# Attention part: gates projected turned, sums of squares on TensorE, one scale for clip and variance, decays in the rotation tables

## The chip, the cores and the metric

The program runs on one core of a Trainium2 chip. The metric is the time of one execution in microseconds (us), measured on the device. Engines are called as in the profile: PE (TensorE matmul), PEld (its weight loads), DVE (VectorE), ACT (ScalarE), POOL (GpSimd), SP (SyncE).

## The reference

Input x is 16 batches of 256 tokens of 128 features, float32. Three layers follow one another, each on the layer-normalised x and added to x: a mixture-of-experts feed-forward (weight 0.5), an attention part, and the same feed-forward again. The feed-forward has a shared expert and eight routed ones (top 2). The attention part, which the change touches, is for 16 heads with keys of 8 and values of 16 features:

```python
q = rotate(x @ Wq + bq);  k = rotate((x @ Wk + bk) * 8 ** -0.5)      # rotation by position, sin and cos
v = x @ Wv + bv;  g = x @ Wg + bg
mask[s, t] = exp(decay[h] * (s - t)) for s >= t, else 0;  mask /= sqrt(mask.sum(-1))
qk = (q @ k.T) * mask
qk = qk / clip(abs(qk.sum(-1)), 1)
out = qk @ v                                          # per head
out = (out - mean(out)) / sqrt(var(out) + 1e-5)       # per head, over its 16 features
return (silu(g) * out) @ Wo + bo
```

## The kernel before, in words

The kernel works in three stages: feed-forward layer 0, the attention part (`retention`), feed-forward layer 1. Between them tokens are scattered to expert rows in HBM and read back. Every engine has its own instruction list, written out by hand; `wait_ge` on semaphores sets the order between engines. No planner is involved: within an engine the order of the Python calls is the order of execution.

The attention part runs 16 batches through a software pipeline of 18 passes (`step(b, like)` in `tensor`, `scalar`, `vector` and `gpsimd`). In pass n, `new` work is the projection of batch n, `mid` work is the scores and outputs of batch n-1, and `old` work is the normalisation, gating and output projection of batch n-2. A batch is two chunks of 128 tokens (`c`), and heads go in groups of four (`g`). Projections and scores take three passes each (high and low parts of float32 in fp32r).

The order within a pass, as far as the change touches it:

- PE (L1012 to L1129): key transpose and sums of the denominator (L1030, L1032), heads of chunk 1 turned back (L1008), scores of groups 0 and 1, q projection, values and gates of chunk 0 (L1016 to L1022), scores 2 and 3, k projection, outputs (L984 to L996) four heads at a time in between further scores, the state matmul (L1078), values and gates of chunk 1, heads of chunk 0, outputs of chunk 1 with the gated result's four transposes (L1099) between them, the next x, output projection (L1127).
- DVE (L1298 to L1402): clip of the denominator and key decay (L1305 to L1309), the masks (L1257) as the scores arrive, sums of squares (L1286) and variance (L1292, L1296), rotations (L1265), values and raw gates with bias (L1275, L1279), reciprocal of the clip (L1363) and its square (L1374), normalisation (L1351), gating (L1368), prefix sums of the keys (L1383). Passes 1, 3, 5, 7, 9 and 11 then take the next block of x (`take_rows`, L1235) with its row statistics; even passes from 4 take statistics for layer 1. Then come the low half of the next x (L1244), squares and variance of chunk 0, and the sum into x (L1401). Even passes from 6 also route for layer 1 (`keep_logits` in the middle, L234); passes 8, 12 and 16 choose experts near their end.
- ACT (L1179 to L1223): copies out of PSUM, high halves, spreading of q over heads (L1155), squares (L1177), the copy of the turned gated result (L1211), Silu (L1221).
- POOL (L915 to L954): the power -0.5 (L901), the factor from it and the reciprocal (L922), the residual with bias, low halves of q and keys, q with decay (L938), the product for the denominator (L943), scatters for layer 1.

The next pass's key transpose waits on PE for the low half of x of DVE (`x_split`) and for POOL's product (`sum_terms_done`), which comes after DVE's scan.

## Time and profile before

| | us |
|---|---|
| median of 3 runs | 879.01 |
| lowest, highest | 878.61, 889.05 |
| profiled execution | 883.46 |
| its span, first to last instruction | 881.6 |
| mean granted PE clock (1 is 2.4 GHz) | 0.896 |
| DVE busy in the span | 713.8 |
| PE matmul busy | 726.7 |
| PE weight load busy | 556.2 |
| POOL busy | 534.5 |
| ACT busy | 512.3 |

Busy time adds up what an engine executes; matmuls are pipelined, so PE's busy time is not work at its peak. A granted clock of 0.50 in a row means 1.2 GHz over the whole stretch. In the rows, "idle before" is time in which the engine did nothing ahead of the instruction, with the releaser behind the arrow.

### The profile page before, as it was taken

How to read it: one execution, taken by the hardware profiler on the slowest of the kernel's cores; microseconds unless marked ns; L12 is line 12 of the kernel's file. 1: busy time of each engine (PE TensorE's matmuls, PEld its weight loads, DVE VectorE, ACT ScalarE, POOL GpSimd, SP SyncE). 2: the span in 40 equal slices, each digit the busy share in tenths (PEclk: the TensorE clock that was granted, in tenths of full speed). 3: DMA queues.
4: the chain of work that ended last, by engine and by line, in shares of the span. 5: the costliest groups of instructions: out<-in, count | busy, mean ns of one | idle time of the engine just before them, and what ended most of it. 6: DMA issues, size and time to landing. Idle time of an engine off the chain costs nothing.

```text
span 881.6 us, 16923 instructions
## 1 busy us (share of the span) xinstructions
PE 726.7 (82%) x4344; PEld 556.2 (63%) x4344; DVE 713.8 (81%) x1907; ACT 512.3 (58%) x1106; POOL 534.5 (61%) x551
## 2 busy tenths in 40 slices
PE   3698649999995269899899988999599999999940
PEld 3577438888884246566666656666377788888830
DVE  5888939999994577998888889886679899999925
ACT  2565428988984244454554545543355689898930
POOL 2777712666667326665565887686847037777770
PEclk9998959999998588998996899986689999999975
DMA  9111534655551400000000000000006255555519
GB/s 308 34 53 49 152 106 136 170 162 162 167 156 46 152 17 9 25 2 1 1 2 7 19 14 14 13 19 20 21 31 188 64 147 165 161 164 163 146 48 288
DMA packets 67850, 79.40 MB, mean 90 GB/s; under 512 B 8880, under 2 KB 49968, under 8 KB 67376
## 3 DMA queue, kind: packets, MB, share of 16 engines
q1 hardware_dynamic: 57808, 58.11, 23.6%
q0 software_dynamic: 9984, 20.60, 6.6%
q8 instruction: 27, 0.44, 0.2%
q14 instruction: 31, 0.25, 0.1%
HBM read 56.00 MB, written 28.00 MB: 95 GB/s over the span
## 4 chain that ended last, share of the span: by engine, by line
PE 61%; DVE 15%; issue 8%; POOL 8%; DMA 4%; ACT 2%; SPq 1%; POOLq 0%; DVEq 0%; ACTq 0%
PE m_bank L63 10%; PE m_bank L65 10%; PE m_bank L64 10%; PE r_score L979 7%; PE r_out L993 5%; POOL scattered L324 4%; POOL y_rows L487 3%; PE m_bank L549 2%; DVE r_probs L1257 2%; PE m_bank L540 2%; PE r_v L1127 2%; DMA y_rows<-m_y,number 1%; PE r_turn L1099 1%; PE m_bank L226 1%; DMA last_y<-y_rows 1%
## 5 line engine op out<-in xcount | busy, mean ns | idle before, releaser
L487 POOL DMA_INDIRECT y_rows<-m_y,number x184 | 197.3, 1072 | 59.4 <-issue 58.4
L703 DVE TENSOR_TENSOR m_h_lo<-m_h,m_h_hi 128x512 fp32r<-128x512 f32 x248 | 171.5, 692 | 3.4
L619 ACT ACTIVATE m_h<-m_bank,bias_of 128x512 f32<-128x512 f32 x184 | 128.7, 699 | 40.7 <-PE m_bank L65 35.0
L693 DVE CAST m_h_hi<-m_h 128x512 fp32r<-128x512 f32 x248 | 110.6, 446 | 24.1 <-ACT m_h L619 23.3
L1257 DVE TENSOR_TENSOR r_probs<-r_score,r_mask 128x512 f32<-128x512 f32 x128 | 87.7, 686 | 30.6 <-PE r_score L979 29.5
L901 POOL TENSOR_TENSOR r_o_rstd<-r_o_var,r_power 128x16 f32<-128x16 f32 x32 | 92.8, 2905 | 24.5 <-DVE r_o_var L1296 24.4
L324 POOL DMA_INDIRECT scattered<-late_rows,place x64 | 67.5, 1055 | 27.9 <-issue 18.9
L63 PE MATMUL m_bank<-m_x_hi,m_w_hi 128*128 128x512 f32 x184 | 80.5, 438 | 3.1 <-DVE m_x_lo L660 3.1
L324 POOL DMA_INDIRECT scattered<-rows,place x64 | 66.3, 1037 | 24.6 <-issue 16.2
L993 PE MATMUL r_out<-r_probs,r_values 128*32 128x128 f32 x1024 | 75.9, 298 | 0.0
L619 ACT ACTIVATE m_h<-m_bank,sh_raw 128x512 f32<-128x512 f32 x64 | 44.0, 687 | 50.3 <-PE m_bank L65 50.2
L65 PE MATMUL m_bank<-m_x_hi,m_w_lo 128*128 128x512 f32 x184 | 73.1, 397 | 0.0
L65 PE MATMUL m_bank<-m_h_hi,m_w_lo 128*128 128x512 f32 x184 | 72.8, 396 | 0.0
L64 PE MATMUL m_bank<-m_x_lo,m_w_hi 128*128 128x512 f32 x184 | 72.7, 395 | 0.0
L63 PE MATMUL m_bank<-m_h_hi,m_w_hi 128*128 128x512 f32 x184 | 72.5, 394 | 0.0
L64 PE MATMUL m_bank<-m_h_lo,m_w_hi 128*128 128x512 f32 x184 | 71.7, 389 | 0.0
L675 DVE TENSOR_TENSOR m_w_lo<-m_w_raw,m_w_hi 128x512 fp32r<-128x512 f32 x92 | 62.7, 682 | 0.0
L993 PEld LDWEIGHTS r_out<-r_probs,r_values 128*32 128x32 f32 x1024 | 43.1, 116 | 25.2 <-issue 14.3
L485 POOL TENSOR_TENSOR turn_row<-turn_row 1x1 f32 (+1 forms) x46 | 10.7, 232 | 79.3 <-DVE number L716 78.9
L593 ACT CAST m_w_hi<-m_w_raw 128x512 fp32r<-128x512 f32 x92 | 58.2, 633 | 0.7 <-PE m_bank L65 0.7
L636 ACT ACTIVATE m_y<-m_bank,tail_of 128x128 f32<-128x128 f32 x184 | 52.2, 372 | 10.6 <-issue 9.0
L979 PE MATMUL r_score<-r_spread_hi,r_keys_hi 32*128 32x512 f32 x128 | 35.0, 543 | 15.1 <-DVE r_probs L1257 13.9
(227 smaller groups left out, 1863.1 us busy)
## 6 DMA issues: line engine op xcount, KB each, us to landing
m_unit_rows<-scattered SPq DMA_DIRECT2D x46, 260.0 KB
m_w_raw<-in_experts SPq DMA_DIRECT2D x46, 258.5 KB
m_w_raw<-in_experts SPq DMA_DIRECT2D x46, 256.0 KB, 2.6
scattered<-in_padding SPq DMA_DIRECT2D x16, 260.0 KB, 4.3
y_in<-y_rows SPq DMA_DIRECT2D x16, 256.0 KB, 4.5
last_y<-y_rows SPq DMA_DIRECT2D x8, 512.0 KB, 7.5
y_rows<-m_y,number POOLq DMA_INDIRECT x184
x<-in_x SPq DMA_DIRECT2D x4, 512.0 KB, 5.7
```

The costliest lines, as they stand in the source:

```text
L63: pe.matmul(out, w_hi, x_hi, start=start, stop=False)
L64: pe.matmul(out, w_hi, x_lo, start=False, stop=False)
L65: return pe.matmul(out, w_lo, x_hi, start=False, stop=stop)
L324: pool.indirect_dma_start(self.scattered, bass.IndirectOffsetOnAxis(ap=self.r["place"][c][:, tile:tile + 1], axis=0), self.rows[k][c][:, j ...
L487: pool.indirect_dma_start(y_rows, bass.IndirectOffsetOnAxis(ap=number[p][:, j:j + 1], axis=0), c["y"][p][:, j, :], None).then_inc(s[f"y_se ...
L619: act.activation(c["h"][:, k, :], up_bank[k][:, :], ACT.Gelu_apprx_tanh, bias=bias).then_inc(s["gelu_done"], 1)
L693: dve.tensor_copy(c["h_hi"][:, p, k, :], c["h"][:, k, :]).then_inc(s["h_high"], 1)
L703: dve.tensor_tensor(c["h_lo"][:, p, k, :], c["h"][:, k, :], c["h_hi"][:, p, k, :].bitcast(F32), ALU.subtract).then_inc(s["h_split"], 1)
L901: pool.tensor_tensor(o_rstd[:, cols], o_var[:, cols], power[:, cols], ALU.pow).then_inc(s["rstd_done"], 1)
L979: last = pe.matmul(score_bank[h % 2][:, :, :], keys_part[q][rows, cols], spread_part[q][rows, :, cols], start=k == 0, stop=k == 2)
L993: last = pe.matmul(out_bank[c][quad:quad + 32, half, :], values[q][:, c, h // 2, h % 2, :], probs[:, c, h, :], start=c == 0 and h % 2 == 0 ...
L1257: dve.tensor_tensor(probs[:, c, 4 * g:4 * g + 4, :], score_bank[g % 2][:, :, :], mask[:, 4 * g:4 * g + 4, :], ALU.mult).then_inc(s["masked ...
```

## The change

- The gates are projected turned: features on partitions, tokens along the row, six matmuls for the batch ahead of the values (`gates`). ACT applies Silu with the bias as it reads PSUM, ahead of the high half of q; DVE no longer adds the gate bias. The gating moves behind the transposes: DVE multiplies the four transposed blocks by the gates as it takes them out of PSUM, in place of ACT's copy.
- The values of both chunks are projected together later in the pass and copied by one DVE operation.
- ACT squares the outputs from PSUM, still turned; PE sums them per head by a matmul with `group_of`; DVE's reductions go.
- One scale for clip and variance: with clip d, DVE forms (eps * d) * d and adds the mean square to it; POOL's power of that is the factor for normalising. Reciprocal, its square and POOL's product go.
- The decays are folded into the rotation tables of q and k. The mask becomes plain ones and zeros for four heads, the prefix sum has no decay, q and keys need no decay multiplications; ACT copies the turned keys first in a pass.
- The outputs run eight heads at a time over four column groups; the state matmul of chunk 1 comes after them. The routing matmuls come ahead of the second half of chunk 0's outputs.

```diff
 # gpsimd
-            pool.tensor_tensor(o_rstd[:, cols], o_var[:, cols], power[:, cols], ALU.pow).then_inc(s["rstd_done"], 1)
+            wait_past(pool, s["normed_done"], (n - 1) // 2)
+            pool.tensor_tensor(factor[:, cols], o_var[:, cols], power[:, cols], ALU.pow).then_inc(s["rstd_done"], 1)
...
-                pool.tensor_tensor(factor[:, :], o_rstd[:, :], inverse[p][:, :], ALU.mult).then_inc(s["factor_done"], 1)
...
-                pool.tensor_tensor(q_dec[p][:, :], q_all[:, P:SEQ], q_decay[:, :], ALU.mult
 # tensor
+        def outputs(c, half, b, q):
+            for j in range(2):
+                for quad in range(4):
+                    h = 8 * half + 2 * quad + j
+                    if h % 4 == 0:
+                        pe.wait_ge(s["masked"], (b - 1) * (CH * HEAD_GROUPS) + c * HEAD_GROUPS + h // 4 + 1)
+                    last = pe.matmul(out_bank[c][quad * 32:quad * 32 + 32, half, :], values[q][:, c * (HEADS // 2) + h // 2, j, :],
+                                     probs[:, c, h, :], start=j == 0, stop=j == 1 and c == 0, skip_group_check=True)
+            if c == 1:
+                last = pe.matmul(out_bank[1][:, half, :], state[:, 8 * half:8 * half + 8, :].rearrange("p h v -> p (h v)"),
+                                 q_all[q][:, P:SEQ], start=False, stop=True, skip_group_check=True)
+        def sum_squares(c, b):
+            pe.wait_ge(s["squared"], (b - 1) * CH + c + 1)
+            wait_past(pe, s["o_var_done"], (b - 2) * CH + c + 1)
+            for half in range(2):
+                last = pe.matmul(out_bank[c][:, 2, half * 8:half * 8 + 8], squares[c][:, half, :], group_of[:, :],
+                                 start=True, stop=True, skip_group_check=True)
+            def gates():
+                wait_past(pe, s["v_kept"], b)
+                wait_past(pe, s["added"], b - 2)
+                for half in range(2):
+                    first = (2 + half) * D
+                    last = three_passes(pe, v_bank[:, half, :], vg_hi[:, first:first + D], vg_lo[:, first:first + D],
+                                        x_hi[:, :], x_lo[:, :])
+            def batch_values():
+                pe.wait_ge(s["g_done"], b + 1)
...
                 score_pair(0, 0, b, q)
+            if old:
+                sum_squares(1, b - 1)
             if new:
...
-                values_and_gates(0)
+                gates()
...
                 outputs(0, 0, b, q)
-                outputs(0, 4, b, q)
                 score_pair(1, 0, b, q)
-                outputs(0, 8, b, q)
                 if turn_block(b) is not None:
                     routing.route(pe, turn_block(b), route_bank)
+                outputs(0, 1, b, q).then_inc(s["out0_done"], 1)
...
-                outputs(0, 12, b, q).then_inc(s["out0_done"], 1)
                 score_pair(1, 2, b, q)
-                values_and_gates(1)
+                batch_values()
                 turn_heads(0, b)
                 outputs(1, 0, b, q)
+                sum_squares(0, b)
-                pe.wait_ge(s["gated_done"], b - 1)
+                pe.wait_ge(s["normed_done"], b - 1)
...
-                outputs(1, 4, b, q)
-                outputs(1, 8, b, q)
+                outputs(1, 1, b, q).then_inc(s["out_done"], 1)
...
-                outputs(1, 12, b, q).then_inc(s["out_done"], 1)
 # scalar
+            act.activation(squares[c][:, :, :], out_bank[c][:, 0:2, :], ACT.Square).then_inc(s["squared"], 1)
+        def keep_keys(b):
+            act.wait_ge(s["k_turned"], b)
+            act.wait_ge(s["sum_taken"], b)
+            act.copy(k_flat[:, :], turn_bank[:, 0:P]).then_inc(s["k_flat_done"], 1)
+        def gate(b, to):
+            act.wait_ge(s["g_ready"], b + 1)
+            for half in range(2):
+                last = act.activation(to[:, half, :], v_bank[:, half, :], ACT.Silu, bias=g_bias[:, half:half + 1])
-                act.copy(y_turned[:, :], turn_bank[:, :]).then_inc(s["y_kept"], 1)
 # vector
+                dve.scalar_tensor_tensor(out=bound[q][:, :], in0=clipped[:, :], scalar=EPS, in1=clipped[:, :],
+                                         op0=ALU.mult, op1=ALU.mult).then_inc(s["bound_done"], 1)
-                keep_values(0, b, p)
-                dve.reciprocal(inverse[q][:, :], clipped[:, :]).then_inc(s["sum_inverted"], 1)
...
                 masks(1, 3, b)
             if new:
-                keep_values(1, b, p)
+                keep_values(b, p)
+            if old:
+                dve.wait_ge(s["y_turned"], b - 1)
+                dve.wait_ge(s["g_done"], b - 1)
+                dve.tensor_tensor(y_turned[:, :].rearrange("p (c h n) -> p c h n", c=CH, h=2),
+                                  turn_bank[:, :].rearrange("p (c h n) -> p c h n", c=CH, h=2),
+                                  g_act[(like - 2) % 3][:, :, :].rearrange("p h (c n) -> p c h n", c=CH), ALU.mult
+                                  ).then_inc(s["y_kept"], 1)
...
 # tables
+    toward = np.exp(decay[of_row][:, None] * np.arange(SEQ)[None, :])
+    turns = np.stack([turns[0] * norm * toward, turns[1] * norm * toward, turns[0] * scaling / toward,
+                      turns[1] * scaling / toward], axis=1)
+    mask = np.repeat((p[None, :] >= p[:, None])[:, None, :], 4, axis=1)
```

## Rows read from the trace of the kernel before

**Rows 1.** The page: busy us and share of the span, each engine's instructions.
```profile
PE 726.7 (82%) x4344; PEld 556.2 (63%) x4344; DVE 713.8 (81%) x1907; ACT 512.3 (58%) x1106; POOL 534.5 (61%) x551
```

**Rows 2.** Stretches: length, engines' busy us, PE clock, DMA; the loop, passes 2, 4, 5, 6.
```profile
312.31:598.93 286.62, 260.15 (x2089) 176.08 (x2089) 244.64 (x710) 142.25 (x359) 186.33 (x173) 0.91 0.04 11
...
331.77:350.17 18.40, 17.52 (x137) 11.67 (x135) 13.74 (x37) 8.39 (x21) 11.06 (x11) 0.87 0.00 1
...
368.41:384.77 16.36, 15.32 (x135) 10.24 (x135) 15.26 (x48) 8.36 (x21) 12.10 (x13) 1.00 0.01 3
384.77:402.97 18.20, 15.80 (x138) 10.54 (x139) 16.86 (x50) 9.96 (x26) 10.40 (x9) 1.00 0.00 1
402.97:423.01 20.04, 19.47 (x147) 13.34 (x147) 15.57 (x49) 10.37 (x26) 12.77 (x15) 0.83 0.00 1
```

**Rows 3.** Timeline of DVE in pass 5: start us, us, engine, line, operation.
```profile
386.38 0.41 DVE L1286 TENSOR_REDUCE r_square_sum<-r_squares 128x16 f32<-128x256 f32 x1
...
389.38 0.42 DVE L1275 TENSOR_TENSOR r_values<-r_v,r_vg_bias 128x256 f32<-128x256 f32 x1
...
390.05 0.68 DVE L1257 TENSOR_TENSOR r_probs<-r_score,r_mask 128x512 f32<-128x512 f32 x1
...
395.07 0.34 DVE L1363 RECIPROCAL r_inverse<-r_clipped 128x32 f32<-128x32 f32 x1
...
395.97 0.68 DVE L1257 TENSOR_TENSOR r_probs<-r_score,r_mask 128x512 f32<-128x512 f32 x1
...
397.24 0.68 DVE L1383 TENSOR_TENSOR_SCAN r_key_sums<-r_decays,r_keys 128x256 f32<-128x256 f32 x1
...
401.46 0.42 DVE L1244 TENSOR_TENSOR r_x_lo<-r_turn,r_x_hi 128x256 fp32r<-128x256 f32 x1
```

**Rows 4.** Timeline of PE in pass 5, in square brackets the idle time before.
```profile
386.95 0.40 PE L65 MATMUL r_v<-r_vg_hi,r_x_lo 128*128 128x512 f32 x1
387.44 0.50 PE L979 MATMUL r_score<-r_spread_hi,r_keys_hi 32*128 32x512 f32 x2
...
389.43 0.66 PE L993 MATMUL r_out<-r_probs,r_values 128*32 128x128 f32 x16
...
393.47 0.49 PE L979 MATMUL r_score<-r_spread_hi,r_keys_hi 32*128 32x512 f32 x2
...
395.70 0.63 PE L993 MATMUL r_out<-r_probs,r_values 128*32 128x128 f32 x8
396.27 0.66 PE L1099 MATMUL r_turn<-ident,r_gated 128*128 128x128 f32 x4
...
401.98 0.30 PE L1030 MATMUL r_turn<-ident,r_keys 128*128 128x128 f32 x1 [1.50 <-issue]
402.12 0.52 PE L1032 MATMUL r_turn<-r_head_of,r_sum_terms 128*128 128x16 f32 x4
```

**Rows 5.** Timelines of DVE and PE at the end of pass 4.
```profile
383.26 0.42 DVE L1244 TENSOR_TENSOR r_x_lo<-r_turn,r_x_hi 128x256 fp32r<-128x256 f32 x1
...
382.97 1.16 PE L1127 MATMUL r_v<-r_o_raw,r_y_turned 128*128 128x128 f32 x8
383.96 0.27 PE L1030 MATMUL r_turn<-ident,r_keys 128*128 128x128 f32 x1
```

**Rows 6.** Timelines: routing in pass 6, scores in pass 9, gating in pass 17.
```profile
411.40 0.19 DVE L234 TENSOR_TENSOR logits<-r_heads,router_b 128x32 f32<-128x32 f32 x1 [0.86 <-PE r_heads L226]
...
464.83 0.50 PE L979 MATMUL r_score<-r_spread_hi,r_keys_hi 32*128 32x512 f32 x2 [0.89 <-DVE r_probs L1257]
...
625.90 0.69 DVE L1368 TENSOR_TENSOR r_gated<-r_normed,r_g_act 128x512 f32<-128x512 f32 x1
```

**Rows 7.** The chain that ended last, at the end of layer 0's scatters: start, us, what.
```profile
113.06 0.96 POOL scattered L324
```

**Rows 8.** Stretches as in rows 2: the end of pass 1 and what follows.
```profile
327.20:329.80 2.60, 0.00 (x0) 0.00 (x0) 2.46 (x10) 0.64 (x2) 0.41 (x1) 1.00 0.15 31
329.80:336.60 6.80, 6.09 (x24) 4.29 (x24) 4.38 (x17) 0.79 (x2) 4.95 (x4) 0.50 0.19 65
```

More of the change, by code:

```diff
@@ L735, in vector, with own_columns @@
         run_steps(dve, step)
-def own_columns(values, c):
-    return values[:, c, :, :, :].rearrange("p h j v -> p h (j v)").rearrange("p h (k v) -> p h k v", v=VD)[:, :, 0:4:3, :]
+def own_columns(values, pairs):
+    return values[:, pairs, :, :].rearrange("p h j v -> p h (j v)").rearrange("p h (k v) -> p h k v", v=VD)[:, :, 0:4:3, :]
 def event(like, first):
@@ L799, in retention @@
     v_bank = psum("v", [P, 2, 2 * D])
-    out_bank = [psum(f"out{c}", [P, 2, P]) for c in range(CH)]
+    out_bank = [psum(f"out{c}", [P, 4, P]) for c in range(CH)]
     route_bank = heads_bank[:, :, :].rearrange("p c n -> p (c n)")
@@ L807, in retention @@
     k_part, k_turn = sb("k_part", [P, SEQ]), sb("k_turn", [P, SEQ])
-    q_all = sb("q_all", [P, SEQ])
+    q_all = [sb(f"q_all{p}", [P, SEQ]) for p in range(2)]
     keys = [sb(f"keys{p}", [P, SEQ]) for p in range(2)]
@@ L859, in prepare @@
         dve.wait_ge(s["weights"], 16 * len(weights))
-        per_head = [v[:, 0:2 * D].rearrange("p (h v) -> p h v", v=VD) for v in (vg_raw, vg_bias)]
+        per_head = [v.rearrange("p (h v) -> p h v", v=VD)
+                    for v in (vg_raw[:, 0:2 * D], *(v_bias[:, c, :] for c in range(CH)))]
         for k, part in enumerate(per_head):
@@ L889, in gpsimd @@
         for p in range(2):
-            last = pool.memset(values[p][:, :, :, :, :], 0.0)
+            last = pool.memset(values[p][:, :, :, :], 0.0)
         last.then_inc(s["zeros_set"], 1)
@@ L982, in score_pair @@
                         last.then_inc(s["scored"], 1)
-        def outputs(c, first, b, q):
-            pe.wait_ge(s["masked"], (b - 1) * (CH * HEAD_GROUPS) + c * HEAD_GROUPS + first // 4 + 1)
-            if c == 1 and first % 8 == 0:
-                pe.matmul(out_bank[1][:, first // 8, :], state[:, first:first + 8, :].rearrange("p h v -> p (h v)"),
-                          q_dec[q][:, :], start=True, stop=False, skip_group_check=True)
-            for h in (first, first + 2, first + 1, first + 3):
-                quad, half = h // 2 % 4 * 32, h // 8
-                last = pe.matmul(out_bank[c][quad:quad + 32, half, :], values[q][:, c, h // 2, h % 2, :],
-                                 probs[:, c, h, :], start=c == 0 and h % 2 == 0, stop=h % 2 == 1,
-                                 skip_group_check=True)
-            return last
+        def outputs(c, half, b, q):
[9 more added lines that the diff above has]
+                                 q_all[q][:, P:SEQ], start=False, stop=True, skip_group_check=True)
+            return last
+        def sum_squares(c, b):
[4 more added lines that the diff above has]
+                                 start=True, stop=True, skip_group_check=True)
+            last.then_inc(s["squares_summed"], 1)
         def turn_heads(c, b):
@@ L1245, in low_x @@
                               ).then_inc(s["x_split"], 1)
+        one_row = t["ones"][:, 0:1].to_broadcast([P, SEQ])
         take_rows(0)
@@ L1282, in sum_squares, with keep_values @@
-        def sum_squares(c, n):
-            cols = slice(c * HEADS, (c + 1) * HEADS)
-            dve.wait_ge(s["squared"], n)
-            dve.tensor_reduce(square_sum[:, cols], squares[:, cols, :], AX.X, ALU.add).then_inc(s["squares_summed"], 1)
-        def variance(c, n, p, inverses):
+        def keep_values(b, p):
+            wait_past(dve, s["out_done"], b - 1)
+            dve.wait_ge(s["v_done"], b + 1)
+            dve.tensor_tensor(own_columns(values[p], slice(0, CH * HEADS // 2)),
+                              v_bank[:, :, :].rearrange("p c (h j v) -> p (c h) j v", j=2, v=VD),
+                              v_bias[:, :, :].rearrange("p c (h j v) -> p (c h) j v", j=2, v=VD), ALU.add).then_inc(s["v_kept"], 1)
@@ L1295, in variance @@
             wait_past(dve, s["rstd_done"], n - 2)
-            dve.tensor_scalar(o_var[:, cols], square_sum[:, cols], EPS, None, ALU.add).then_inc(s["o_var_done"], 1)
+            dve.scalar_tensor_tensor(out=o_var[:, cols], in0=out_bank[c][:, 2, 0:HEADS], scalar=1.0 / VD,
+                                     in1=bound[p][:, cols], op0=ALU.mult, op1=ALU.add).then_inc(s["o_var_done"], 1)
         def step(b, like):
@@ L1317, in step @@
             if old:
-                variance(1, 2 * b - 2, p, b - 1)
+                variance(1, 2 * b - 2, p)
             if new:
```

189 lines of the change are left out of this document (66 added, 123 removed).

## The prediction

> **What bounds the kernel now.** I read the page first, then the stages, the passes of the attention loop, and inside one pass the timelines of DVE and PE beside each other. On the page PE looks busiest with 82%, DVE follows with 81% [rows 1]. That is an average; the change lies in the attention loop, and the stage table gives that loop's first fifteen intervals 286.62 us of the 881.6 us span, 19.1 us a pass, with PE 260.15 us busy, DVE 244.64, POOL 186.33 and ACT 142.25 [rows 2]. ACT and POOL have room in every pass shown [rows 2].
>
> Pass 5 (384.77 to 402.97, clock 1.00) shows what ends last. DVE has the tail: the last mask at 395.97, the scan at 397.24, the rows of the next block with their statistics, and the low half of x at 401.46 [rows 3]. PE has finished its work and sat idle 1.50 us when the next pass's key transpose starts at 401.98, 0.1 us after that low half ends at 401.88 [rows 3, 4]. In pass 4, with half as much block work in DVE's tail, both come together: the low half of x ends at 383.68, PE's output projection starts at 382.97 and takes 1.16, and the next transpose starts at 383.96 [rows 4, 5]. So the loop is a ring through both engines, not one engine's list: what DVE sheds counts only up to the next point where it waits for PE.
>
> **The change part by part.** The sum is made against the profiled execution, 883.46 us (span 881.6); the median of the three runs is 879.01, and I carry the difference over to it. Costs are distances between starts where rows give them, since neighbouring instructions overlap by some 0.08 us.
>
> *Front of a pass, up to the fourth mask.* The first values-and-gates pair leaves DVE between 389.38 and 390.05: 0.67 us gone [rows 3]. Against it PE sums squares ahead of the q projection; the nearest row is the two matmuls of the key sums, 0.52 as shown [rows 4], of which the end overlaps what follows. I take 0.37; it can hardly be under 0.2, and may be 0.6 where the clock is half. PE had a little slack here: the third gate matmul ends at 387.35 and the next scores start at 387.44 [rows 4], 0.09 apart and somewhat more in issue, say 0.2. So the scores, and DVE's third mask, come 0.15 later. Net 0.52 earlier at the fourth mask. From there to the scores at 393.47 nothing of the ring changes, so those start at 392.95.
>
> *From those scores to the scan.* DVE loses the reciprocal, the gating and the squared inverse, 0.90 between 395.07 and 395.97, and its two 256-wide values copies become one of 512 [rows 3]. It would be free at 395.75: last mask at 395.97 - 0.52 - 0.90 = 394.55, then two 512-wide operations of 0.60. But the gating is not gone: it now multiplies the transposed result, and so waits for PE's four transposes. PE's way there was 3.46 us (393.47 to 396.27 + 0.66 [rows 4]). It keeps the scores, the values (the same columns in six matmuls), the head transposes; the eight heads of a half come at once, which costs 0.66 for sixteen instructions instead of 0.63 for eight [rows 4]; the state matmul moves behind them, 0.1 for draining; a second sum of squares adds 0.37. That is 3.96, so the transposes end at 396.91, where they end now (396.93). DVE waits 1.16 us, multiplies for 0.60 (a 512-wide operation from PSUM, as a mask; 0.9 at worst if the turned pattern reads slowly) and scans at 397.51 to 397.53: 0.29 **later** than at present. Queued behind the waiting multiplication are the scan, the block rows, the statistics and the low half of x, and behind that PE's whole next pass. The two half groups that PE saves after the transposes, 0.56 each, fall into its idle time.
>
> *Pass by pass.* Passes 3, 5, 7, 9, 11 end with block rows: 5 x 0.29 = +1.5. Pass 4, where PE had been level with DVE: +0.2. Passes 6, 8, 10, 12, 14 route; there DVE's logits waited 0.86 us for PE [rows 6], and the new order puts the routing matmuls ahead of the last half group (0.56), so 0.29 - 0.56, five times: -1.4. After the passes that choose experts DVE is late at the top and PE waited 0.89 us for it (464.83 [rows 6]): the missing reductions (0.41 [rows 3] each, two), one variance step and the key decay give back 0.8 in passes 9 and 13, -1.6. Pass 1 has no multiplication to wait for: -0.9; pass 2, -0.5; 13 and 15, without a DVE tail, -0.4. In the last pass all hangs on one chain; its gating, 0.69 [rows 6], takes the place of ACT's copy behind the transposes. Less what the later multiplication costs in pass 16, I take -0.5. Together -3.6.
>
> *Costed at nothing.* New waits: ACT's key copy waits for DVE's clip, with a heads copy queued behind it that nobody needs for microseconds; PE's values wait for ACT's gates, whose matmuls end near 387.4 while the values follow the scores of 393.47 [rows 4], 6 us later. ACT takes the key copy and the gates earlier and drops a copy of 512; in pass 5 it is 9.96 of 18.20 us busy [rows 2], and the work that covers it is DVE's way to the q sum, which ACT waits for. If that cover went, two 256-wide gate operations would show, 0.8 us a pass by DVE's 0.41 for that width [rows 3]. POOL loses two operations in front of its waits. Preparing one more bias copy, a reduction and a multiply-add of 256, some 0.8 us of DVE, lies beside POOL's scatter chain at 113.06 [rows 7], which ends that stage; the smaller tables are loaded before it too.
>
> *The clock.* PE will stand idle longer at the end of the five block passes: it ends 1.1 us sooner (two half groups) and starts 0.3 later, so 2.9 instead of 1.50. The rows show both outcomes: after 1.50 us idle the clock stayed at 2.4 GHz (1.00), after 2.60 and more at the end of pass 1 it stood at 1.2 GHz (0.50) for 6.80 us [rows 8]. The price is pass 2 against pass 4: 18.40 against 16.36, though pass 4 has more work: 2.0 us [rows 2]. Passes 6 and others of the five that follow already contain a low stretch (0.83 [rows 2]), so I count half of five: +5. The block tails behind a half-clock PE add about 1. Sum: -3.6 + 5 + 1 = +2.4, that is 886 for the profiled execution and **881 us** for the median.
>
> **The rivals.** *DVE is the bound* (chance 0.18). If the transposes came early enough, DVE's net saving counts: 2.77 us removed (a reduction 0.33, a variance step 0.20, two values pairs 1.34, and 0.90 [rows 3]), 1.40 added (two 512-wide operations, two small ones), 1.37 a pass over fourteen full passes, -19: **860**. For it speaks that DVE is busy through the whole of pass 5; against it that PE's transposes stand where they stood. The Trainium skill, Perfetto Trace Analysis, Identifying the Most-Contended Engine, judges PE by its weight loads rather than matmul time and says to relieve the engine with the highest occupancy first. By that rule the page's 63% of weight loads makes DVE with 81% the engine to relieve, and this rival is the result; the trace agrees on DVE's tail, not on the stretch before it.
>
> *PE's clock falls more often* (chance 0.16). Place: the top of the passes after block rows, and others whose idle time at the end grows by about 1.2. Price 2.0 each; it decides once nine passes more than I counted start at half clock: +2.4 + 9 x 2.0 = +20, **899**. For it: the idle stretch at the end of pass 1 was followed by a fall at once [rows 8]. Against it: 1.50 us was not, and several passes have a low stretch already. The Trainium skill, TensorE: Matmul & The Clock Gate, HAM oscillation, describes this: bursts separated by long waits let the gate close, so that each next burst starts slow. By that rule the rival's time holds; the trace agrees for pass 1 and no further.
>
> *It is not what it says*: the eight heads at once might not run side by side when ordered over four column groups, which would add 0.5 three times a pass before or after the transposes, +8 to +16 in all: **887 to 895**. The row of sixteen in 0.66 speaks against it; it lies inside the range (0.04).
>
> **How the numbers follow.** Forecast 0.62, its own range 869 to 891: 0.29 a pass may be 0 or 0.7 (sum of squares at 0.2 or 0.63, multiplication at 0.9), +-5 us, and the clock 0 to +10. With the nearer halves of the first two rivals, 863 to 897 leaves out 0.1 on each side. The bound of 2% (17.6 us, about what a measurement can tell from no change) stands at 861.4 and 896.6: faster 0.17, from the first rival; slower 0.15, from the second; within 0.68.
>
> **What would show it.** Right: DVE idle about 1 us ahead of the multiplication of the turned result, released by PE's transposes; the scan no earlier in the pass than now; the fourth mask half a microsecond earlier; PE idle over 2.5 us after the projection in block passes. Wrong: no wait ahead of that multiplication (then the first rival), or half clock at the top of most passes (the second). The forecast also fails if the second sum of squares costs far from 0.37, or if the gates on ACT delay the q copy.

## The result, and the profile after

The changed kernel takes **923.58 us** (median of four runs, 921.67 to 933.66) against 878.81 before: ratio 1.051, 95% interval 1.040 to 1.062. It is slower by some 45 us, where 881 and no change were forecast. The profiled execution took 921.67 us.

The page of the changed kernel, its busy line and the granted clock in 40 slices, beside [rows 1]:

```profile
PE 757.4 (82%) x4568; PEld 596.6 (65%) x4568; DVE 680.6 (74%) x1765; ACT 506.5 (55%) x1122; POOL 515.8 (56%) x519
...
PEclk9999879999995769986875687589578999999985
```

DVE lost 33 us of work, as the change says. PE shows 31 us more busy time, not less, and in the slices of the attention loop its clock is mostly between five and eight tenths. Stretches of the loop, columns as in [rows 2]: passes 3, 5, 6 and 7 (here from key transpose to key transpose), and the whole loop from the first key transpose to the last residual; the last line is the whole loop of the kernel before:

```profile
350.22:368.69 18.47, 14.45 (x149) 10.60 (x150) 14.94 (x40) 8.04 (x22) 9.54 (x6) 1.00 0.07 18
386.81:405.27 18.46, 14.44 (x149) 10.59 (x150) 14.98 (x40) 9.57 (x26) 10.34 (x8) 0.99 0.01 3
405.27:433.10 27.83, 27.59 (x162) 20.64 (x162) 13.73 (x39) 10.12 (x27) 10.76 (x9) 0.52 0.00 1
433.10:451.67 18.57, 14.46 (x150) 10.61 (x151) 15.04 (x40) 9.56 (x26) 10.60 (x10) 1.00 0.00 1
309.39:669.97 360.58, 316.73 (x2455) 235.17 (x2455) 229.51 (x630) 144.56 (x393) 197.41 (x161) 0.75 0.03 10
...
311.05:630.55 319.50, 283.95 (x2237) 192.44 (x2237) 262.23 (x771) 151.55 (x380) 210.30 (x192) 0.88 0.04 12
```

So the loop takes 41.1 us more, and the profiled executions differ by 38.2: all of the loss lies in the loop. The passes that run at 2.4 GHz are hardly longer: 18.47 against 18.02 between the key transposes of [rows 4] and [rows 5]. The loss sits in passes like the sixth, 27.83 us at clock 0.52, of which the trace shows PE busy for 27.59. A mean of 0.88 and of 0.75 makes 2 x 0.12 x 319.5 = 77 us at 1.2 GHz before and 2 x 0.25 x 360.6 = 180 after; added up record by record it is 74 and 183. A change of the granted clock from 2.4 to 1.2 GHz is called a fall below, and a pass in which DVE takes rows of the next block (1, 3, 5, 7, 9 and 11) a block pass.

How pass 5 ends, DVE first and then PE (idle time before an instruction in square brackets):

```profile
392.55 0.68 DVE L1265 TENSOR_TENSOR r_probs<-r_score,r_mask 128x512 f32<-128x512 f32 x1
...
398.16 0.68 DVE L1281 TENSOR_TENSOR r_values<-r_v,r_v_bias 128x512 f32<-128x512 f32 x1
399.92 0.69 DVE L1360 TENSOR_TENSOR r_y_turned<-r_turn,r_g_act 128x512 f32<-128x512 f32 x1 [1.07 <-PE r_turn L1106]
400.53 0.68 DVE L1368 TENSOR_TENSOR_SCAN r_key_sums<-ones_row,r_keys 128x256 f32<-128x256 f32 x1
...
404.75 0.42 DVE L1251 TENSOR_TENSOR r_x_lo<-r_turn,r_x_hi 128x256 fp32r<-128x256 f32 x1
```

```profile
398.88 0.51 PE L991 MATMUL r_out<-r_group_of,r_squares 128*128 128x8 f32 x4
399.25 0.63 PE L1106 MATMUL r_turn<-ident,r_normed 128*128 128x128 f32 x4
399.81 0.65 PE L978 MATMUL r_out<-r_probs,r_values 128*32 128x128 f32 x16
...
400.94 1.06 PE L1132 MATMUL r_v<-r_o_raw,r_y_turned 128*128 128x128 f32 x8
405.27 0.45 PE L1038 MATMUL r_turn<-ident,r_keys 128*128 128x128 f32 x1 [3.27 <-DVE r_x_lo L1251]
```

DVE waits 1.07 us for the transposes, and everything behind that, down to the low half of x, is late. PE waits 3.27 us for that low half, where it waited 1.50 [rows 4]; the clock falls at 404.8, before that wait is over, and stays down for 27.3 us, to 1 us before the end of pass 6.

### The profile page after: what moved, and what is told of

Its sections match the earlier page's. It is cut to its first block, busy times and chain, and to the rows that moved or that the text cites. A ratio compares the mean times of both kernels' runs of the same rounds, so it can differ in the third digit from the quotient of the medians.

```text
span 919.8 us, 17183 instructions
## 1 busy us (share of the span) xinstructions
PE 757.4 (82%) x4568; PEld 596.6 (65%) x4568; DVE 680.6 (74%) x1765; ACT 506.5 (55%) x1122; POOL 515.8 (56%) x519
## 4 chain that ended last, share of the span: by engine, by line
PE 64%; DVE 14%; issue 7%; POOL 5%; DMA 4%; ACT 3%; SPq 2%; POOLq 0%; DVEq 0%; ACTq 0%
PE m_bank L63 11%; PE m_bank L65 10%; PE m_bank L64 10%; PE r_score L966 7%; PE r_out L978 3%; PE m_bank L549 2%; POOL y_rows L487 2%; PE m_bank L540 2%; PE r_out L991 2%; DVE r_probs L1265 2%; DMA y_rows<-m_y,number 1%; PE r_v L63 1%; PE r_out L982 1%; PE r_qk L63 1%; PE r_turn L1106 1%
## 5 line engine op out<-in xcount | busy, mean ns | idle before, releaser
L487 POOL DMA_INDIRECT y_rows<-m_y,number x184 | 193.1, 1049 | 61.9 <-issue 60.7
L896 POOL TENSOR_TENSOR r_factor<-r_o_var,r_power 128x16 f32<-128x16 f32 x32 | 92.8, 2905 | 15.2 <-DVE r_o_var L1291 14.9
L930 POOL TENSOR_TENSOR r_sum_terms<-r_q_all,r_key_sums 128x256 f32<-128x256 f32 x16 | 13.8, 861 | 78.9 <-DVE r_key_sums L1368 78.9
L636 ACT ACTIVATE m_y<-m_bank,tail_of 128x128 f32<-128x128 f32 x184 | 52.1, 372 | 10.2 <-issue 5.5
L978 PE MATMUL r_out<-r_probs,r_values 128*32 128x128 f32 x1024 | 52.6, 337 | 0.0
L966 PE MATMUL r_score<-r_spread_hi,r_keys_hi 32*128 32x512 f32 x128 | 39.1, 607 | 9.2 <-DVE r_probs L1265 9.2
```

The lines of the kernel that those rows point to most:

```text
L487: pool.indirect_dma_start(y_rows, bass.IndirectOffsetOnAxis(ap=number[p][:, j:j + 1], axis=0), c["y"][p][:, j, :], None).then_inc(s[f"y_se ...
L896: pool.tensor_tensor(factor[:, cols], o_var[:, cols], power[:, cols], ALU.pow).then_inc(s["rstd_done"], 1)
L966: last = pe.matmul(score_bank[h % 2][:, :, :], keys_part[q][rows, cols], spread_part[q][rows, :, cols], start=k == 0, stop=k == 2)
L978: last = pe.matmul(out_bank[c][quad * 32:quad * 32 + 32, half, :], values[q][:, c * (HEADS // 2) + h // 2, j, :], probs[:, c, h, :], start ...
```

## The experiments

The theory of the wait: PE's pause at the end of a pass makes the clock fall. Rivals: the outputs eight heads at a time, or the new matmuls of 8 columns, keep it low. "Ratio" is to the kernel before, run beside it on the same chip; "loop clock" is the mean granted clock from the first key transpose to the last residual, where the profiled execution lies within 0.7% of the median.

| kernel | median us | ratio, 95% | loop clock |
|---|---|---|---|
| before | 878 to 883 | 1 | 0.88 |
| changed | 923.6 | 1.051 (1.040 to 1.062) | 0.75 |
| changed, heads in fours | 917.0 | 1.041 (1.037 to 1.045) | - |
| changed, scan first | 906.7 | 1.029 (1.025 to 1.034) | 0.76 |
| changed, block passes filled | 902.8 | 1.027 (1.023 to 1.030) | 0.81 |
| changed, transposes early | 889.5 | 1.011 (1.006 to 1.016) | 0.79 |
| changed, sums of 128 columns | 903.5 | 1.025 (1.018 to 1.031) | 0.82 |
| before, outputs of eight | 890.2 | 1.011 (1.006 to 1.016) | 0.79 |
| before, DVE slowed | 903.5 | 1.029 (1.026 to 1.033) | 0.85 |
| before, slowed, eight | 902.7 | 1.027 (1.021 to 1.033) | 0.79 |
| before, 8-column matmuls | 891.8 | 1.013 (1.005 to 1.021) | 0.86 |
| before, slowed, eight, 8-column | 919.4 | 1.035 (1.024 to 1.045) | - |
| before, ends filled | 878.7 | 1.002 (0.996 to 1.007) | 0.91 |
| changed, early, wide sums | 880.8 | 1.000 (0.997 to 1.004) | 0.85 |
| changed, scan first, ends filled | 882.9 | 0.998 (0.993 to 1.003) | - |
| the same, routing later | 881.4 | 1.000 (0.995 to 1.004) | 0.90 |
| changed, early, ends filled | 874.2 | 0.998 (0.991 to 1.004) | - |
| the same, more, routing later | 872.4 | 0.996 (0.990 to 1.001) | - |
| changed, early, all waits filled | 865.2 | 0.979 (0.970 to 0.987) | 0.92 |
| **the same, first pass too** | **857.8** | **0.976 (0.973 to 0.979)** | 0.96 |

### Lengthening the wait in the kernel before

Two multiplications of 128 x 512 with no use, ahead of the low half of x:

```diff
+ if block_in(like):
+     for _ in range(2):
+         chain.then(dve.tensor_tensor(normed, mask[:, 0:4], mask[:, 0:4], ALU.mult))
  if like + 1 < BATCH:
      low_x(b + 1)
```

> The kernel before, whose work is all left in place, with two more multiplications of 128 x 512 (some 0.66 us each, results unused) on VectorE ahead of the low part of x in the six passes in which it takes a block's rows: TensorE's wait at their end grows by some 1.4 us, to about what it is in the changed kernel (3.27 us). Theory of the wait: the chain itself gives 6 x 1.4 = 8 us, and the clock falls behind the wait as in the changed kernel, so that the loop's time at half clock goes from 74 us towards 140 to 180: 900 to 925. Rival (something else in the change holds the clock low, the wait alone does little): 8 us and a fall or two of 3.4 us: 885 to 892.

Pass 5 and the loop, as stretches, and the start of pass 6 on PE:

```profile
391.19:410.66 19.47, 15.59 (x137) 10.36 (x136) 18.06 (x51) 9.94 (x25) 10.90 (x10) 1.00 0.00 1
309.83:646.71 336.88, 292.42 (x2237) 198.14 (x2237) 268.33 (x783) 151.39 (x380) 211.74 (x192) 0.85 0.04 11
```

```profile
410.66 0.30 PE L1030 MATMUL r_turn<-ident,r_keys 128*128 128x128 f32 x1 [2.97 <-issue]
```

903.5 us, +25. In the profiled execution (897.99, the fastest of its four) the loop is 17.4 us longer. The block passes at full clock are 19.47 - 18.02 = 1.45 longer, 8.7 us in six; the other half comes with the clock, in a kernel whose PE work is unchanged. The wait theory had the time right (900 to 925) but expected 140 to 180 us at 1.2 GHz; by the mean clock it is 2 x 0.15 x 337 = 101.

The outputs alone, eight heads at a time, with DVE untouched:

```diff
- outputs(0, 0); outputs(0, 4); score_pair(1, 0); outputs(0, 8); ...; state; outputs(0, 12)
+ outputs(0, half=0); score_pair(1, 0); ...; outputs(0, half=1); state
- outputs(1, 4); outputs(1, 8); turn_x; outputs(1, 12)
+ outputs(1, half=1); turn_x
```

> The kernel before with one part of the change alone: the outputs of eight heads at a time over four column groups, in the changed order. Theory of the outputs: the clock stays at half for long stretches as in the changed kernel: 905 to 925. Theory of the wait: VectorE's chain is untouched; TensorE is shorter by up to 23 us of which the full-clock passes, which VectorE sets, show little: 870 to 885.

```profile
345.93:364.00 18.07, 13.64 (x135) 9.29 (x136) 16.88 (x49) 8.41 (x22) 10.24 (x8) 1.00 0.06 18
```

```profile
442.80 0.30 PE L1032 MATMUL r_turn<-ident,r_keys 128*128 128x128 f32 x1 [3.00 <-DVE r_x_lo L1241]
```

890.2: between the two expectations. A block pass is as long as before, 18.07, since DVE sets it. PE has less to do in it (13.64 us against 15.62 in pass 5 of the kernel before, from key transpose to key transpose), so what it saved became waiting: 3.00 us in place of 1.50. The loop's clock went from 0.88 to 0.79. A saving on an engine that was not the last cost 10 us.

Both edits together:

> The kernel before with the outputs of eight heads at a time and, together with that, the two added multiplications on VectorE at the end of a block's pass: TensorE is done sooner and its successor starts later, the two things that lengthen its wait, without anything else of the change. Theory of the wait: the wait at the end of block passes is over 4 us, and what the two did apart (+12 and +25 us) adds or more: 910 to 930, the time of the changed kernel, with 150 to 200 us of the loop at half clock. Rival (some other part of the change is needed for its time): 890 to 905, no more than the slowed kernel alone.

902.7, not over 910: with the slowing in place the shorter outputs cost nothing that the intervals show. The rival was right that these two are not enough for 923.

Heads in the old order, four and four, in the changed kernel:

```diff
- for j in range(2):
-     for quad in range(4):
-         h = 8 * half + 2 * quad + j
+ for first in (8 * half, 8 * half + 4):
+     for h in (first, first + 2, first + 1, first + 3):
```

> The changed kernel with the heads' outputs of four heads at a time, in the order of heads of the kernel before; everything else as changed. Theory of the outputs: eight heads side by side leave TensorE less at work in a stretch (52.6 us of outputs in place of 75.9), and at half clock that keeps the clock from rising; the long stretches at half clock (26.8 us in pass 6) become short, the loop's time at half clock falls from 183 us to near the 74 us of before, and the time comes to 880 to 895. Theory of the wait: the falls come from the 3.27 us that TensorE waits at the end of a block's pass, which this edit leaves; the time stays at 915 to 930. If neither counts and only the outputs' own length does, some 4 us more than the changed kernel.

917, with an interval that overlaps the changed kernel's. That is the side of the wait theory, but the edit did not undo what it was meant to, so it decides nothing about the outputs. At full clock the sixteen records of a half still took 0.66 us, as in the changed order; two groups of four that follow each other run as fast as eight ordered over four column groups. So the order of heads is not what the change saved by; that it is the other work between two groups is likely, but no run varies that alone:

```profile
434.87 0.66 PE L977 MATMUL r_out<-r_probs,r_values 128*32 128x128 f32 x16
```

### Shortening or filling the wait in the changed kernel

The scan moved ahead of the multiplication by the gates:

```diff
+ scan: keys -> key_sums
  multiplication by the gates: turn_bank -> y_turned
- scan: keys -> key_sums
```

> The changed kernel with VectorE's scan over the keys (0.68 us) ahead of the multiplication of y by the gates, so that it fills the 1.07 us that VectorE waits there. Theory of the wait: VectorE's chain to the next pass gets 0.68 us shorter, TensorE's wait at the end of a block's pass goes from 3.27 to some 2.6 us, full-clock block passes from 18.47 to 17.8 us (-4 us over the loop), and the clock falls less often: 885 to 905. Theory of the outputs: the clock does as before the edit, and only the passes' own 0.68 us in some seven passes are gained: 915 to 922.

906.7, just above the expected range. The full-clock block passes went from 18.47 to 17.5, a little more than expected, but the loop's clock hardly changed (0.76).

Fourteen matmuls that nothing reads, behind the output projection of block passes:

```diff
+ if mid and new and block_in(like):
+     for _ in range(14):
+         pe.matmul(qk_bank[:, 0:512], qk_hi[:, 0:P], qk_hi[:, 0:512], start=True, stop=True)
```

> The changed kernel with 14 more matmuls (128 x 512, all into the bank of the query projection, where nothing reads them) at the end of each of the six passes in which VectorE takes the rows of a block, behind the output projection, where TensorE waited 3.27 us. At the full clock they take some 3 us and lie in that wait. Theory of the wait: the clock no longer falls there, the loop's time at half clock goes from 183 us to under 100 and the time to 880 to 895. Theory of the outputs: the clock is as low as before in all passes, and where it is low the 14 take 6 us each time: 925 to 950.

The end of pass 3, where no idle time is left ahead of the key transpose:

```profile
357.24 1.06 PE L1132 MATMUL r_v<-r_o_raw,r_y_turned 128*128 128x128 f32 x8
358.05 3.46 PE L1138 MATMUL r_qk<-r_qk_hi 128*128 128x512 f32 x14
361.58 0.30 PE L1038 MATMUL r_turn<-ident,r_keys 128*128 128x128 f32 x1
```

902.8, 21 us less for 84 more matmuls, though not 880 to 895. Passes 2 and 4 stayed at full clock: pass 2 took 15.44 us where it took 21.91. But the clock now fell behind other waits: 1.42 us at the end of pass 4, which is not filled, 0.86 ahead of the routing matmuls in passes 6, 10, 12 and 14. The length of a wait alone does not decide: in the changed kernel pass 5 follows the same wait of 1.42 us and runs at 0.99.

The transposes moved ahead of chunk 0's head transposes and of the first outputs of chunk 1:

```diff
+ if old and mid: transposes of normed -> turn_bank; y_turned
  if mid:
      turn_heads(0, b)
      ...
      outputs(1, 0, b, q)
      sum_squares(0, b)
- if old: transposes of normed -> turn_bank; y_turned
```

> The changed kernel with the transposes of the scaled heads 1.6 us earlier on TensorE, ahead of the turning of chunk 0's outputs and the first outputs of chunk 1, so that VectorE no longer waits 1.07 us for them ahead of the multiplication by the gates. Theory of the wait: the chain to the next pass is some 1 us shorter, block passes at full clock go from 18.47 to 17.5 us, TensorE's wait at their end from 3.27 to some 2.3 us, and the time comes to that of the kernel with the scan first (907) or a little under: 895 to 910. Rival (VectorE's time is set by something else, say the masks of chunk 1, whose scores now come later): no gain, 915 to 930.

DVE goes straight on from the values to the multiplication; no idle time stands there any more, and PE's wait is 2.18:

```profile
402.80 0.68 DVE L1287 TENSOR_TENSOR r_values<-r_v,r_v_bias 128x512 f32<-128x512 f32 x1
403.40 0.68 DVE L1366 TENSOR_TENSOR r_y_turned<-r_turn,r_g_act 128x512 f32<-128x512 f32 x1
```

```profile
408.75 0.30 PE L1038 MATMUL r_turn<-ident,r_keys 128*128 128x128 f32 x1 [2.18 <-issue]
```

889.5, 34 us under the changed kernel by moving four instructions; the block passes take 17.3, and that is 0.7 less than before the change. It beats the expectation of 895 to 910.

Every pass's end filled: in the kernel with the scan first, in the same with the routing matmuls behind the second outputs, and in the kernel before (there six and two):

```diff
+ if mid and new:
+     for _ in range(10 if block_in(like) or choose_quarter(like) is not None else 5):
+         pe.matmul(qk_bank[:, 0:512], qk_hi[:, 0:P], qk_hi[:, 0:512], start=True, stop=True)
```

```diff
- if turn_block(b) is not None: routing.route(pe, turn_block(b), route_bank)
  outputs(0, 1, b, q).then_inc(s["out0_done"], 1)
+ if turn_block(b) is not None: routing.route(pe, turn_block(b), route_bank)
```

> The changed kernel with the scan ahead of the multiplication of y, and matmuls of 128 x 512 that nothing reads at the end of every pass: ten where VectorE takes rows or chooses experts, five in the others. Theory of the wait: both gains add (17 us for the scan alone, 21 for the filling alone): 875 to 892, with the loop's time at half clock under 100 us. Rival (the two do the same thing once): 898 to 906.

> As the kernel with the scan first and the filled pass ends, and the routing matmuls behind the second half of chunk 0's outputs, where ScalarE's copy is ready and TensorE doesn't wait 0.85 us for it; in the runs so far the clock fell a few us behind that wait in four or five of the five routing passes that have it. If such waits inside a pass bring falls, the routing passes 6, 10, 12 and 14 lose their 6.8 to 10.2 us at half clock and the time is some 8 to 15 us under the kernel without this edit; if not, the same within 3 us.

> The kernel before with matmuls of 128 x 512 that nothing reads at the end of its passes: six where VectorE takes rows or chooses experts, two in the others. Its waits there are short (1.50 us in block passes). Theory of the wait: of 74 us at half clock in the loop those that follow a pass's end go, and the falls inside routing passes stay: 865 to 878. Rival (the kernel before loses nothing at its pass ends, and what is filled in only delays): 880 to 890.

882.9: the two gains add. Moving the routing made no difference that the intervals show, against the expected 8 to 15; the 0.85 us wait there turned into one of 0.68 ahead of the last scores. The kernel before gains nothing from filling, 878.7, just above the expected 865 to 878, though its loop clock rises from 0.88 to 0.91: its waits were short, and where PE ends last the filling is in the way (pass 4 takes 17.01 us in place of 16.54).

### What keeps the clock low

Waits alone gave the kernel before some 25 of the 45 us, but do not account for the 27 us at 1.2 GHz around pass 6, in which PE is shown busy almost without a break. Of what the change added to PE, the sums of squares are the odd ones, matmuls of 8 columns. In the changed kernel, each replaced by a matmul of 128 columns (the sums themselves are left out, so the result is not right):

```diff
- pe.matmul(out_bank[c][:, 2, half * 8:half * 8 + 8], squares[c][:, half, :], group_of[:, :], ...)
+ pe.matmul(out_bank[c][:, 2 + half, :], t["ident"][:, :], squares[c][:, half, :], ...)
```

> The changed kernel with each sum of squares replaced by a matmul of the identity with the squares, 128 columns in place of 8 (same number of matmuls and loads of the same size; the sums are left out, VectorE reads a column of squares in their place). Theory that the 8-column matmuls hold the clock low: the stretches at half clock, 17 to 27 us long, shorten to 3 to 14 us as in the kernel before, and in spite of the longer matmuls the time falls to 895 to 910. Rival (the waits alone): the clock as in the changed kernel, 920 to 932.

```profile
357.53 0.61 PE L991 MATMUL r_out<-r_squares,ident 128*128 128x128 f32 x4
...
363.96 0.30 PE L1038 MATMUL r_turn<-ident,r_keys 128*128 128x128 f32 x1 [3.27 <-DVE r_x_lo L1251]
```

```profile
309.56:656.11 346.55, 292.37 (x2455) 218.41 (x2455) 230.56 (x630) 144.31 (x393) 197.84 (x161) 0.82 0.03 11
```

903.5, **20 us less for more work**. The wait at the end of a block pass is the same 3.27, the four records take 0.61 us in place of 0.51, and by the granted clock's records it falls 19 times in the loop and not 15. But it rises sooner: up to pass 15 the longest stretch at 1.2 GHz is 10.2 us in place of 27.3. So two things are apart: how often the clock falls, and how long it stays low, which is longer with the 8-column matmuls.

The counterproof, two such matmuls at the same two places of the kernel before, alone and with the other two parts:

```diff
+ for half in range(2):
+     pe.matmul(out_bank[c][:, 2, half * 8:half * 8 + 8], t["ident"][:, :], t["ident"][:, 0:8], ...)
```

> The kernel before with two matmuls of 8 columns (identity with eight of its columns, nothing reads the result) at each of the two places of a pass at which the changed kernel sums squares. Theory that such matmuls hold the clock low: 890 to 905, with the loop's time at half clock well over 74 us. Rival: TensorE's 0.4 us each, one of them ahead of the transposes in the chain, and no more: 880 to 889.

> The kernel before with all three: the outputs of eight heads at a time, the two added multiplications on VectorE at the end of a block's pass (the two together gave 902.7), and the 8-column matmuls. Theory that these hold the clock low: 915 to 930, the changed kernel's time. Rival: 902 to 910.

891.8 and 919.4. Alone they cost 1.3% (9 us), of which 0.27 a pass (18.29 against 18.02) is their own length, some 4 us in fourteen passes. The clock falls nine times in the loop, as often as before, but the loop has 93 us at 1.2 GHz (2 x 0.14 x 333) in place of 74. On top of the other two the ratio goes from 1.027 to 1.035, of which the intervals overlap. The kernel before with all three parts comes near the changed one (1.035, 1.024 to 1.045, against 1.051, 1.040 to 1.062); whether anything else of the change is needed for the rest is not settled.

With the earlier transposes, and with the sums kept right by repeating each column of the group table sixteen times:

```diff
- pe.matmul(out_bank[c][:, 2, half * 8:half * 8 + 8], squares[c][:, half, :], group_of[:, :], ...)
+ pe.matmul(out_bank[c][:, 2 + half, :] as (8, 16), squares[c][:, half, :],
+           group_of[:, :].unsqueeze(2).to_broadcast([P, 8, 16]), ...)      # DVE reads every sixteenth
```

> The changed kernel with the transposes of the scaled heads ahead (889.5) and no filling, and the sums of squares with each column of the group table sixteen times over, so that each of their matmuls has 128 columns in place of 8 and VectorE reads every sixteenth; the result is the same. Theory that 8-column matmuls hold the clock low: 870 to 882, with long stretches at half clock gone, though TensorE has some 0.5 us a pass more to do. Rival (with the shorter wait they no longer matter): 889 to 897.

880.8, ratio 1.000 against 1.011, the intervals apart, and by the mean clocks 2 x 0.15 x 315 = 95 us at 1.2 GHz against 2 x 0.21 x 328 = 138: the columns still matter when the wait is shorter, and this kernel is level with the one before without any filling.

### The waits that were left

The earlier transposes with the pass ends filled as above (ten and five); then with twelve and six, pass 0 too (six), and the routing matmuls later:

> The changed kernel with the transposes of the scaled heads ahead (as in the run that gave 889.5) and the pass ends filled (ten and five matmuls). Theory of the wait: block passes stay at 17.3 us, the falls behind pass ends go, and the time is 860 to 875, under the kernel before. Rival (the filling gives back only what the earlier transposes gave already): 880 to 890.

> As the last, with twelve and six matmuls, also at the end of pass 0 (behind the turning of its keys), and the routing matmuls behind the second half of chunk 0's outputs. Theory of the wait: the fall at the top of pass 1 goes (10 to 24 us at half clock in the last runs) and those of routing passes shorten: 852 to 868. Rival (the fall there comes from work at the loop's start and not from the wait): within 4 us of the last kernel.

874.2 and 872.4, the first within its range, the second above it. In the first of the two the clock fell in all five routing passes, 1.3 to 1.7 us after the start of a wait of 0.85 us ahead of the routing matmuls (here pass 6), and in passes 9 and 13 beside one of 2.01 ahead of the last scores:

```profile
405.21 0.50 PE L226 MATMUL r_heads<-router_w,x_t_all 128*128 128x8 f32 x3 [0.85 <-ACT x_t_all L220]
```

The wait has a rival there. The routing matmuls are eight of 8 columns, and in pass 6 of the kernel before no wait stands ahead of them; still the clock is at 2.4 GHz up to 411.70, 1.4 us after they start, and at 1.2 GHz from there on:

```profile
410.31 1.06 PE L226 MATMUL r_heads<-router_w,x_t_all 128*128 128x8 f32 x8
...
401.98:411.70 9.72, 9.15 (x78) 6.46 (x78) 8.00 (x24) 4.82 (x12) 8.57 (x7) 1.00 0.01 3
411.70:415.10 3.40, 3.40 (x17) 1.94 (x17) 2.30 (x5) 2.38 (x6) 1.69 (x2) 0.50 0.00 0
```

Passes 10 and 14 of the kernel before do the same, 8 and 12 do not. In the two kernels with the routing later, where 0.3 us of waiting was left ahead of them, the clock still fell in four of the five passes, 2.3 to 4.4 us after the routing matmuls started. So these falls may belong to the routing matmuls as much as to the wait; no run separates the two.

Both waits were filled too, into the bank of the transposes, which is free between the key copy and the transposes:

```diff
+ if turn_block(b) is not None: fill(4, b)      # ahead of routing.route
+ if place_quarter(b) is not None: fill(9, b)   # ahead of score_pair(1, 2)
```

In a second kernel pass 0 ended with eighteen in place of five:

```diff
- for _ in range(10 if ... else 5):
+ for _ in range(18 if like == 0 else 10 if ... else 5):
```

> The changed kernel with the earlier transposes and the filled pass ends (ten and five; 874 so far), the end of pass 0 filled too, and matmuls that nothing reads also ahead of the two waits inside passes behind which the clock still fell: four ahead of the routing matmuls (TensorE waited 0.85 us there), nine ahead of the last scores of passes 9 and 13 (2.01 us). Theory of the wait: the loop's time at half clock falls from 93 us to under 50: 855 to 866. Rival (falls there have another cause): 870 to 880.

> As the kernel that gave 865.2, with eighteen matmuls that nothing reads at the end of pass 0 in place of five, since TensorE still waited 2.98 us there and the clock fell for 17 us at the top of pass 1, the last long stretch at half clock ahead of pass 16. Theory of the wait: pass 1 comes from 21.7 us to 16 or 17 us and the time to 857 to 862. Rival (that fall comes from the loop's start, not from the wait): 863 to 868.

865.2, then 857.8, both within their ranges, with ratios whose intervals overlap; pass 1 goes from 21.7 to 15.99 us. The last kernel's busy line of the page; its passes 7 and 8 and its loop as stretches; and the routing matmuls of pass 6:

```profile
PE 730.1 (85%) x4743; PEld 582.3 (68%) x4743; DVE 679.5 (79%) x1765; ACT 506.3 (59%) x1122; POOL 513.6 (60%) x519
```

```profile
413.18:430.45 17.27, 16.55 (x160) 12.40 (x159) 14.54 (x39) 9.57 (x26) 9.96 (x9) 1.00 0.00 1
430.45:449.26 18.81, 18.80 (x176) 14.56 (x176) 14.88 (x46) 10.04 (x27) 12.06 (x11) 1.00 0.01 1
312.27:606.64 294.37, 281.80 (x2613) 214.07 (x2611) 227.36 (x630) 144.26 (x393) 195.14 (x161) 0.96 0.04 13
```

```profile
403.81 0.39 PE L1000 MATMUL r_turn<-r_qk_hi 128*128 128x512 f32 x1
404.04 0.95 PE L226 MATMUL r_heads<-router_w,x_t_all 128*128 128x8 f32 x8
```

No wait stands ahead of the routing matmuls, and the clock stays at 2.4 GHz through passes 1 to 15. The outputs of eight heads, the sums of squares and the routing matmuls are all still there: with the waits filled, none of them brings a fall. PE executes 175 more records than in the changed kernel and is busy for 27 us less. The kernel is 2.4% faster than the one before (2.1 to 2.7%). The kernel before with all its waits filled was not tried, so how much of this is the change's own saving is open.

## Why the prediction was wrong

*The front of a pass.* The fourth mask was put 0.52 us earlier in the pass; it is 392.55 - 386.81 = 5.74 after the key transpose against 390.05 - 383.96 = 6.09 [rows 3, 5], so 0.35 earlier.

*From the scores to the scan.* The transposes were to end where they did: they end 13.07 after the key transpose, against 12.97 [rows 4, 5]. DVE's wait was put at 1.16 and is 1.07; the multiplication takes 0.61 to the next start, 0.60 was taken. The scan is at 13.72 against 13.28 [rows 3, 5]: 0.44 later, forecast 0.29, the difference mostly the front. Five block passes at full clock cost 2.2 us and not 1.5.

*The idle time of PE.* 2.9 was forecast, 3.27 measured. The mechanism and the place were right.

*The clock: the step that failed.* The term was +5 and +1: half of five falls at 2.0 us each, the price read from pass 2 against pass 4 [rows 2, 8]. The loop lost 41 us, nearly all of it here. A microsecond at 1.2 GHz cost what the rows said: pass 2 holds 4.8 us of it (331.77 to 336.60 [rows 2, 8]) and lost 2.0, some 0.4 for each; the loop got 109 us more of it (183 for 74) and lost 41, again some 0.4. What was wrong is how much time at 1.2 GHz comes. Two or three more falls of 4.8 us are some 12 us in place of 109. By the granted clock's records it falls 15 times in the loop where it fell 9 times before, behind all five block passes and not half of them. And I took the stretch in pass 2 as what any fall brings, but in the changed kernel a stretch lasts up to 27 us: pass 6 takes 27.83, against 20.26 before, measured alike, and 17.65 in the last kernel, where it runs at 2.4 GHz. The change put 8-column matmuls into the passes, which I costed by their length alone (0.37).

*The shed work of PE.* The prediction let the two half groups "fall into its idle time" and counted them there, as 1.1 us of longer idle time, so that their price was part of the clock term of +5. The outputs alone cost the kernel before 10 us: the idle time went from 1.50 to 3.00 and the loop's clock from 0.88 to 0.79.

*The rivals.* "PE's clock falls more often" is the one that came true in kind. Its 899 took some eleven more falls at the same 2.0; six came, most of them longer, and it was 25 short. The Trainium skill, TensorE: Matmul & The Clock Gate, HAM oscillation, describes bursts of matmuls between long waits for DMA, each of which starts slow; the traces agree on the slow start, here behind a wait of 3.27 us for DVE, and it is gone once the waits are filled. In pass 6 the low clock lasted 27.3 us, nearly to the end. "DVE is the bound" was wrong for the changed kernel, and that the last kernel's 857.8 comes near its 860 is largely luck: with the transposes early a block pass is 0.7 us shorter than before (17.3 for 18.02), where the rival had 1.37, and the rest comes from a loop clock of 0.96 in place of 0.88. "It is not what it says" was wrong: sixteen records took 0.65 us.

*Chances.* Slower had 0.15 and the range ended at 897. The range took the clock term at 0 to +10, bounded by the price of one kind of fall from one pair of passes.

## What to carry to other kernels

Where PE waits for another engine at the end of each turn, time saved on PE, or added to the other engine, can lengthen that wait, and the granted clock of the turns that follow can cost more than the wait itself (here 2.2 us by the block passes' own length, of 41). Look at the granted clock stretch by stretch after every such change. Move the producers of the wait earlier first (four transposes, -34 us here); then matmuls that nothing reads can fill what is left, as long as they end before the real work is ready.

## What was not expected

- A stretch at 1.2 GHz lasted 27 us with PE shown busy for 27.59 of 27.83 us.
- Four records of 8 columns take 0.51 us, four of 128 take 0.61; with the second, the changed kernel is 20 us faster (ratio 1.025 for 1.051), and the one with early transposes 9 us (1.000 for 1.011). Why the clock answers to them these runs do not show.
- Short waits inside a pass count too, or what follows them: with 0.85 us ahead of the routing matmuls in five passes, 2.01 us in two and part of the end of pass 0 filled, the ratio went from 0.998 to 0.979, the intervals apart, and no routing pass had a fall any more.
- The clock also falls with no wait ahead: in pass 6 of the kernel before 1.4 us after the start of eight matmuls of 8 columns, where the longest wait since the key transpose was 0.48 us.
